# Causal attention: the next batch's projections, rotation and split moved into the end of group 0 and into group 1

## The edit

In the causal layer alone, the preparation is moved to other steps: the turn from (1,1) to (0,13), the queries from (1,4) to (0,15), their rotation from (1,8) to (1,1), the keys from (1,14) to (1,4), theirs from (2,2) to (1,8), the two splits from (1,12) and (2,7) to (1,6) and (1,12). Each split takes four steps, the last of them on GpSimd. VectorE's and GpSimd's steps of the rotation move with them. In SyncE's queue both parts' stores stand ahead of the rows of maxima of (2,6), where one stood ahead and one behind.

```diff
-SPLIT_AT = {..., CAUSAL: [(1, 12), (2, 7)]}
+SPLIT_AT = {..., CAUSAL: [(1, 6), (1, 12)]}
-TURN_AT = {DECAYED: (0, 15), CAUSAL: (1, 1)}
-QUERIES_AT = {DECAYED: (1, 3), CAUSAL: (1, 4)}
+TURN_AT = {DECAYED: (0, 15), CAUSAL: (0, 13)}
+QUERIES_AT = {DECAYED: (1, 3), CAUSAL: (0, 15)}
+KEYS_AT = {DECAYED: (1, 14), CAUSAL: (1, 4)}
@@ SyncE
-                for i in range(n // 2):
+                for i in range(n if kn == CAUSAL else n // 2):
                     store_parts(p, kn, 1 - par, i)
                 if ka:
                     load_max_rows(scored(b, 2, par, ka, kp))
-                for i in range(n // 2, n):
+                for i in range(n if kn == CAUSAL else n // 2, n):
                     store_parts(p, kn, 1 - par, i)
@@ TensorE
-                        if (g, u) == (1, 8) and kn == CAUSAL:
+                        if (g, u) == (1, 1) and kn == CAUSAL:
                             take_bank(qrot_taken, p - decayed + 1)
-                        if (g, u) == (1, 14) and kn:
+                        if (g, u) == KEYS_AT.get(kn):
                             take_bank(k_taken, p + 1)
-                        if (g, u) == (2, 2) and kn == CAUSAL:
+                        if (g, u) == (1, 8) and kn == CAUSAL:
                             take_bank(krot_taken, p - decayed + 1)
@@ VectorE: scaled<-bank for qrot (1,9) -> (1,2), k (1,14) -> (1,4), krot (2,2) -> (1,8)
@@ GpSimd: the sum of both products of q (1,9) -> (1,3), of k (2,3) -> (1,9)
```

More of the change, by code:

```diff
@@ L51 @@
 STACKS = {DECAYED: [Q_UP, Q_DOWN, K_DOWN, K_UP], CAUSAL: [Q_UP, K_DOWN]}
-SPLIT_AT = {DECAYED: [(1, 6), (1, 9), (2, 2), (2, 6)], CAUSAL: [(1, 12), (2, 7)]}
+SPLIT_AT = {DECAYED: [(1, 6), (1, 9), (2, 2), (2, 6)], CAUSAL: [(1, 6), (1, 12)]}
 SUM_IN_SAME = {8: 0, 12: 1}
@@ L709, in body @@
                     for u in range(UNITS):
-                        if (g, u) == (1, 9) and kn == CAUSAL:
+                        if (g, u) == (1, 2) and kn == CAUSAL:
                             dve.wait_ge(qrot_made, p - decayed + 1)
@@ L808, in body @@
                             dve.sem_inc(q_taken, 1)
-                        if (g, u) == (1, 14) and kn == CAUSAL:
+                        if (g, u) == (1, 4) and kn == CAUSAL:
                             dve.wait_ge(k_made, p + 1)
@@ L921, in body @@
                                                         minus_half[:, :], ALU.pow).then_inc(chain_done, 1)
-                        if (g, u) == (1, 9) and kn == CAUSAL:
+                        if (g, u) == (1, 3) and kn == CAUSAL:
                             wait_apart(pool, pool_passed, qrot_taken, p - decayed + 1)
@@ L925, in body @@
                               .then_inc(scaled_ready, 1)
-                        if (g, u) == (2, 3) and kn == CAUSAL:
+                        if (g, u) == (1, 9) and kn == CAUSAL:
                             wait_apart(pool, pool_passed, krot_taken, p - decayed + 1)
```

## The computation

```python
x = x + layernorm(decayed_attention(layernorm(x)))       # all keys, scores times a decay
z = layernorm(x)                                          # kept for the sum below
h = z + causal_attention(rmsnorm(z, g1))                  # the part that the change touches
x = x + layernorm(h + moe(rmsnorm(h, g2)))                # 8 experts, 2 for each token

def causal_attention(x):                                  # x: 16 batches x 512 x 128, f32
    q, k, v = x @ wq, x @ wk, x @ wv                      # 16 heads of 8
    q = q * cos + rotate_half(q) * sin
    k = k * cos + rotate_half(k) * sin
    s = where(later key, -inf, q @ k.T * 8 ** -0.5)
    return (softmax(s) @ v) @ wo
```

## The kernel as it stood

| what | value |
|---|---|
| median time | 2810.21 us |
| profiled execution's own time | 2815.17 us |
| its span | 2813.4 us |
| PE, DVE, ACT, POOL busy | 73%, 65%, 55%, 44% of the span |
| near load, issue to landing (median of all) | 8.1 us |
| one causal batch: near load issued | 1541.45 us |
| same batch: turn of the maxima of step (3,6) | 1542.73 us |
| turn of the normalised rows, step (1,1) of the batch behind | 1570.6 us |
| x_in load of that batch, issue to landing | 6.6 us |

### Profiler output for the unedited kernel

How to read it: one execution, slowest core, us unless ns; L and a number is a source line. 1 busy time by engine, 2 the same in 40 slices (tenths; PEclk the granted TensorE clock), 3 DMA queues, 4 the chain that set the end, 5 groups by cost and what they waited for, 6 DMA issues and landing times. The chain is left out here.

```text
span 2813.4 us, 60471 instructions
## 1 busy us (share of the span) xinstructions
PE 2047.8 (73%) x15467; PEld 897.6 (32%) x15467; DVE 1814.8 (65%) x6236; ACT 1537.5 (55%) x2969; POOL 1231.5 (44%) x2050
## 2 busy tenths in 40 slices
PE   3888888888888888888878788888871111499960
PEld 1233222223323333322222222232221111488850
DVE  3787778787778787666667666666633333466656
ACT  1687777777777776755556555555551111244423
POOL 1354445454445444433334333333323555355556
PEclk9999999999999999977789778888875555699985
DMA  4344434443344444332233322333205000332224
GB/s 115 96 104 106 110 105 126 102 108 105 104 105 104 105 121 98 79 80 62 65 71 90 79 62 65 70 88 76 63 17 173 31 31 29 95 113 94 72 71 143
DMA packets 246413, 248.53 MB, mean 88 GB/s; under 512 B 21750, under 2 KB 216136, under 8 KB 245896
## 3 DMA queue, kind: packets, MB, share of 16 engines
q1 hardware_dynamic: 236968, 225.80, 31.9%
q0 software_dynamic: 9088, 18.89, 2.0%
HBM read 130.95 MB, written 115.20 MB: 87 GB/s over the span
## 5 line engine op out<-in xcount | busy, mean ns | idle before, releaser
L615 ACT ACTIVATE probs<-score_b 128x640 f32<-128x640 f32 (+4 forms) x2048 | 1113.2, 568 | 663.6 <-PE score_b L470 380.2
L742 DVE CUSTOM_DVE_ANT_0 junk<-score_a,decay 128x512 bf16<-128x512 f32 x1024 | 683.5, 686 | 235.2 <-PE score_a L447 217.9
L447 PE MATMUL score_a<-near 48*128 48x512 bf16 (+3 forms) x1552 | 569.1, 379 | 234.9 <-DVE maxima L742 162.7
L488 PE MATMUL heads_sum<-probs,values 128*9 128x256 f32 (+3 forms) x6144 | 567.3, 475 | 0.1
L447 PEld LDWEIGHTS score_a<-near 48*128 48x128 bf16 x1552 | 146.2, 95 | 801.8 <-DVE maxima L742 563.6
L742 DVE CUSTOM_DVE_ANT_0 junk<-score_a,causal 128x128 bf16<-128x128 f32 (+3 forms) x528 | 252.5, 488 | 211.0 <-PE score_a L447 187.0
L470 PE MATMUL score_b<-near 51*128 51x512 bf16 (+3 forms) x1024 | 315.3, 351 | 83.1 <-ACT probs L615 79.8
L868 POOL TENSOR_SCALAR_AFFINE_SELECT probs<-probs 128x512 f32<-128x512 f32 x256 | 163.2, 637 | 444.5 <-ACT probs L615 444.3
L861 POOL TENSOR_SCALAR_AFFINE_SELECT probs<-probs 128x512 f32<-128x512 f32 x256 | 175.6, 686 | 375.1 <-ACT probs L615 375.0
L464 PE MATMUL score_b<-near 51*128 51x128 bf16 (+3 forms) x1024 | 307.5, 309 | 2.9 <-ACT probs L615 1.4
L466 PE MATMUL score_b<-far 51*128 51x512 bf16 (+3 forms) x1024 | 296.3, 304 | 0.0
(11 more groups left out here) (200 smaller groups left out, 3154.3 us busy)
## 6 DMA issues: line engine op xcount, KB each, us to landing
near<-split_terms SPq DMA_DIRECT2D x128, 384.0 KB, 8.1
split_terms<-parts SPq DMA_DIRECT2D x96, 384.0 KB, 3.1
split_terms<-parts SPq DMA_DIRECT2D x96, 256.0 KB, 3.1
far<-split_terms SPq DMA_DIRECT2D x256, 96.0 KB, 2.5
split_terms<-parts SPq DMA_DIRECT2D x96, 128.0 KB, 3.4
rows<-gathered_rows SPq DMA_DIRECT2D x39, 264.0 KB, 2.7
x_in<-in_x SPq DMA_DIRECT2D x32, 256.0 KB, 3.3
rows<-returned_rows SPq DMA_DIRECT2D x32, 256.0 KB, 3.4
```

Source lines behind the costliest of these rows:

```text
L447: nc.tensor.matmul(ps[:, 0:keys], head_rows(par, Q_UP, h, TERM_ROWS)[:, P * qt:P * (qt + 1)], head_rows(par, K_DOWN, h, TERM_ROWS)[:, 0:ke ...
L488: last = nc.tensor.matmul(heads_sum[32 * j:32 * j + HD + 1, first:end], values[par][:, kt, HEADS_PER_GROUP * g + j, :], probs[:, slot, at: ...
L615: nc.scalar.activation(probs[:, u, 0:wide], score_b[u % 2][:, first:first + wide], ACT.Exp).then_inc(b_exped, 1)
L742: nc.vector.tensor_tensor_reduce(out=junk[:, u % 4, 0:keys], in0=ps[:, 0:keys], in1=table, scale=1.0, scalar=NEG, op0=op, op1=ALU.max, acc ...
```

## On the chip

Change in run time: +4.9%.

The changed kernel took 2944.29 us (median of 4 runs, 2939.85 to 2954.95) against 2810.05 us before: 1.049 times as long, 95% interval 1.044 to 1.053, or 134 us more. The forecast was 2767 us.

What follows compares the result with a forecast made beforehand. TensorE was taken to set the pace in the causal layer. 43 us (stop gone) + 40 (clock holds) - 40 (new stops) made some 43 us less than 2810.05: 2767 us, range 2722 to 2806.

Steps and rivals of the forecast that it cites:

- The stop for the near stacks goes, 43 us: Causal batch starts: TensorE's 2.8 us wait for the next batch's near stacks should go, 15 or 16 times, some 43 us.
- The clock then holds, 40 us: Steps behind the batch-start stop: full clock should hold, worth at most 3.9 us, counted as 2.5 us a batch, 40 us.
- New stops of 2.5 us a batch, 40 us: Moved turn, queries, rotation and keys: TensorE waits for VectorE's rows and on one bank, charged 2.5 us a batch, 40 us.
- The engines' work stays the same: Whole kernel: the engines' work and the bytes stay the same; no time was added or taken off for it.
- The other side, 2828 us: Stop at (0,13) grows to 4 us, low clock returns there, about 2828 us; slower by over 0.3% was given 0.08.

## Looking back

### Why the prediction was wrong

Steps are written (g,u): step u of group g, with four groups of 16 steps in a batch.

**The main cause.** The change takes TensorE's two key products, at (1,14) and (2,2), out of the stretch around the start of group 2. Without them the granted clock falls from 2.4 to 1.2 GHz in steps (2,0) to (2,7) in all 15 batches traced; before the change it never fell in those eight steps. Group 2 takes 15.3 us instead of 12.0. Two products that nobody reads, put at the old places, removed every one of these falls and 71 of the 134 us (2944 to 2873 us), though TensorE does more work then. With the key products left at their old steps and only the queries' part of the change made, none of these falls came either (2878 us, group 2 at 12.6 us); with the keys alone moved, and their split at (2,0), inside that stretch, they came in 14 of 15 batches (2855 us, group 2 at 15.2 us).

What TensorE did before these falls is this: it waits there for ScalarE's exponentials, and the copy on ScalarE that splits the next batch's keys into bf16 parts, which itself waits for VectorE, makes that wait longer. TensorE stands 0.85 us a batch in steps (2,0) to (2,3) instead of 0.35; in the batch shown it was busy 2.49 of 3.52 us, instead of 2.75 of 3.13. That the products held the clock by filling this wait is not shown: before the change TensorE was busy only 2.34 of 4.00 us in group 1 of one batch, and the clock did not fall behind it. Not run was the change with its second split at another step and no products in their old places, so how much of the pause is the split's part stays open; with the products there, the split at that step costs no clock.

**The second cause.** The turn of the next batch's normalised rows, now at (0,13), waits 1.3 us for VectorE, and the queries' product, at (0,15), 1.0 us for ScalarE's copy of the turned rows. Group 0 takes 18.7 us instead of 14.7. With the normalisation two steps sooner, which halves the first of these waits, the kernel took 2909 us, 35 us less. With that and the unread products it took 2827 us, 1.006 times before: 118 of the 134 us came back with these two, and they add, roughly. The last 17 us were not traced to one step: the execution that was traced took 2810 us, and in it group 0 was 1.9 us a batch longer than before the change and group 3 2.5 us shorter.

Point by point, as the prediction went:

- *The stop for the near stacks goes, 43 us* (a batch's first score step waiting for its operands from memory). Right. No wait for them is left in the causal batches, and in four of the six kernels without this stop group 3, to which the stop counts, takes 12.2 to 12.8 us instead of 14.8: 2.0 to 2.6 us a batch were there to gain, against 2.8 counted. In the other two, the changed kernel and the one with the normalisation sooner, it takes 14.5 and 14.8 us, of which 6.8 and 8.3 us are at half clock, so there the low clock ate the gain.
- *The clock then holds, 40 us.* Wrong, and the first step that failed. The low clock behind the stop was put down to the stop alone. With the stop gone and the key products moved, but the queries at their old places, the clock still fell around the start of group 0 in 9 of 15 batches (15 before), and group 0 gained 0.8 us a batch (14.7 to 13.9) where 2.5 were counted. So the transfer's stop was not the only thing that brings it down there; what does was not isolated.
- *New stops of 2.5 us a batch, 40 us.* The waits came to 1.3 + 1.0 us, near the forecast, but by luck: the turn alone was forecast at 2.4 us, and the queries' wait for ScalarE's copy was not in the forecast. The forecast also took the start of VectorE's last write of the rows, 1569.1 us, for its end, which is 0.34 us later. What lies around the waits was missed: steps (0,12) to (0,15) went from 3.05 to 7.79 us, since the moved turn and queries ran there, and 5.7 of these 7.8 us are at half clock. Group 1, which they left, did not get shorter (17.3 to 18.4 us): it took the keys instead.
- *The engines' work stays the same.* True in sum, and that is where the step that cost most was passed over: work that is moved is also work taken away somewhere. The prediction priced the places to which the products went and put the one that they left at nothing; there the clock fell, which cost 3.3 us a batch in group 2 and 71 us with what follows it.
- *The other side, 2828 us.* This rival named the stop at (0,13) and a low clock there, the second cause. The main cause is absent from it, so its time was far too low as well.

That the earlier load disturbed group 2 by its traffic was the nearest other reading. It doesn't fit: with the unread products the stretch carried 108 to 143 GB/s at full clock, and with the keys sooner and the queries as before the clock fell, in the batch shown, in a stretch with 0 GB/s.

In the changed kernel the clock fell in every batch from 1250 to 2150 us, and no wait of TensorE in that time was longer than 2.1 us. The waits with the largest totals there (total us, times, longest):

```profile
PE score_b L471 <- ACT probs L616: 65.1, 127, 2.1
PE bank L534 <- DVE xr L767: 17.4, 13, 1.7
```

The Trainium skill, "TensorE: Matmul & The Clock Gate", section "A second HAM failure mode: psum-queue depth-cycling", tells of a kernel whose short pauses between groups of matmuls made the clock go up and down. The trace agrees, with 42 falls in 15 batches.

### What to carry to other kernels

Where TensorE waits on other engines for part of a loop, a product placed in that part can be more than work: here it held the clock. Before moving one, read TensorE's waits and the granted clock in the stretch that it leaves as well as in the one that it enters; here, with two products gone, the same eight steps took 8.02 instead of 5.61 us. The busy time alone doesn't forecast this (2.34 of 4.00 us brought no fall elsewhere), so try it: unread products at the old places tell in one run what the products were worth there. They have to stand where the PSUM bank is free; at a step where VectorE had yet to read it, they added a stop of 1.5 us a batch. A stop that is taken away gave back about its own length here (2.0 to 2.6 of 2.8 us); that the clock comes back with it has to be seen in a stretch without the stop.

### What was not expected of the hardware

More work made the kernel faster: two unread products of about 1.3 us each at full clock (0.70 + 0.59 us) in each batch gave 71 us back. And the low clock lasts far longer than the stretch ahead of it: in the batch shown, 3.52 us with TensorE busy 2.49 us were followed by 12 us at half clock, through steps in which TensorE was busy 7.24 of 8.02 us and 4.21 of 4.21 us.
